# Keys spread by one VectorE instruction, PSUM banks dealt anew, and twelve of sixteen value copies on GpSimd, in a fused eight-core transformer kernel

## Chip, cores and metric

The kernel runs on 8 cores of one Trainium2 chip, as one program; each core computes half of the tokens of one of four sequences in its last stage and the whole sequence before it, with no exchange between cores. The metric is the device time in microseconds of the slowest core.

The engines are called TensorE (PE, with its weight loads as PEld), VectorE (DVE), ScalarE (ACT), GpSimd (POOL) and SyncE (SP).

## The reference, cut to what matters

Four residual blocks in a row on x of shape (4, 512, 128), each with a layer norm behind it. The third, on which the change works, is a four-layer transformer with causal linear attention of 16 heads of 8 numbers:

```python
def _causal_linear_attention(q, k, v):      # chunks of CHUNK tokens
    KV = jnp.einsum('bnchd,bnche->bnhde', k, v)
    Ks = jnp.sum(k, axis=2)
    KVcum = jnp.cumsum(KV, axis=1) - KV
    Kcum = jnp.cumsum(Ks, axis=1) - Ks
    inter = jnp.einsum('bnchd,bnhde->bnche', q, KVcum)
    den_inter = jnp.einsum('bnchd,bnhd->bnch', q, Kcum)
    scores = jnp.einsum('bnchd,bnkhd->bnhck', q, k)
    scores = jnp.where(mask, scores, 0.0)
    intra = jnp.einsum('bnhck,bnkhe->bnche', scores, v)
    den_intra = jnp.transpose(jnp.sum(scores, axis=-1), (0, 1, 3, 2))
    return (inter + intra) / (den_inter + den_intra + ATT_EPS)[..., None]
for l in range(L):                          # L = 4
    q, k, v = x @ Wq[l] + bq[l], x @ Wk[l] + bk[l], x @ Wv[l] + bv[l]
    att = _causal_linear_attention(elu(q) + 1, elu(k) + 1, v)
    y = x = ln(x + att @ Wo[l] + bo[l])
    x = ln(x + gelu(y @ W1[l] + b1[l]) @ W2[l] + b2[l])
```

The first block is a pooled attention, the second a projection with signed weights, and the fourth a mixture of eight experts.

## The kernel before

Everything is fp32. A core holds its sequence of 512 tokens as two groups of 256. The transformer is run in eight units (`UNITS`), one for each pair of a layer and a group: units 0 and 1 are layer 0, units 2 and 3 layer 1, and so on. The program is written out for each engine as a list of calls, and the order of the calls is the order of the work on that engine. Semaphores join the engines. In one turn of the loop over `u`, every engine does the attention part of unit u and the second half (first norm, projections up and down, second norm) of unit u - 1.

The attention works in eight chunks of 32 tokens a group. For a chunk, one matmul makes the scores of all 16 heads: the keys are laid out four times side by side (`keys_g`, 128 x 8 chunks x 4 x 32), each copy masked to one head out of four by a column of `same_g`, and the queries are laid out likewise in 32-row blocks (`queries_j`, four ScalarE copies). In `keys_g` three of the four copies are made by VectorE (`spread_keys`, L1006, semaphore s_kg) and the fourth by GpSimd (`spread_last_keys`, L1293, semaphore s_kp). The scores of four chunks fill one PSUM bank (`s_ps`, L433). VectorE masks them to be causal (`mask_scores`, L1034) into `probs`.

The running sums of the keys are a scan (`sum_keys`, L1012, k_sum); GpSimd multiplies them by the queries (`weigh_key_sums`, L1311, qk_sum), and TensorE adds them up by head (`denominators`, L439). The states, keys times values for a chunk, are 32x32 matmuls (`states`, L420) into columns 256 and up of the banks 1 to 4 (`kv_ps`). VectorE reads them (`prefix_states`, kv L1018) and scans them (state L1027). The values are copied to head blocks by 16 small copies (`spread_values`, L285): eight by GpSimd behind qk_sum, eight by VectorE behind the state scan. TensorE then attends in two steps into one accumulator `o_ps`: `attend_before` (L452, with the states) and `attend_within` (L462, with probs and values_g). The division (L1045), the output projection (`wo_ps`, L471) and the residual sum y1 (L1051) end the unit.

Beside it run, of unit u - 1: z1 (L886), its transposes (L480), x1T on ScalarE (L750), the projection up (`mlp_up`, L491), four GELUs on ScalarE (L766, behind a table load), the projection down (`mlp_down`, L501), of which the first half wants two of the GELUs, and the residual sum y2 (L1063). GpSimd makes the weighted residual of the first norm (`residual1`, L1316 and L1320).

Score banks were 3 and 4, so the score matmuls had to wait for VectorE's read of kv (semaphore s_kv) in both halves; `o_ps` and `wo_ps` shared bank 5. A helper `keep_clock(n)` (L329) issues n dummy matmuls with the identity, five of them behind the query projection.

Unit 1 differs: its keys and queries are projected and mapped in the turn of unit 0, so its spread of keys stands behind the division of unit 0.

## Time and profile before

| | us |
|---|---|
| median of 3 runs (lowest, highest) | 190.96 (189.75, 192.53) |
| the profiled execution | 190.28 |
| its span, slowest core (core 4) | 188.5 |
| spans of the eight cores | 185.6 to 188.5 |
| TensorE busy (matmul) | 166.9, 89% |
| VectorE busy | 146.1, 78% |
| ScalarE busy | 107.3, 57% |
| GpSimd busy | 74.4, 39% |

The span goes from the first to the last instruction of a core; the time of an execution has some 1.8 us around it. Times in the rows count from the span's start. The first two blocks fill the first 30 us, the eight units run to about 141 us, and the last second half, the final norms and the experts fill the rest. The busy time of an engine is no measure of what it costs: what counts is the chain of work, in which each instruction is followed back to what released it.

### The profile page before, as it was taken

The page shows a single profiled execution, that of the slowest core. Times are in us where ns is not written, and L with a number is a line of the kernel's source. Part 1 is how long each engine was busy: PE and PEld are TensorE (multiplying, and loading weights), DVE is VectorE, ACT ScalarE, POOL GpSimd, SP SyncE. Part 2 cuts the span into 40 slices and gives each one's busy share as a digit, 9 for nine tenths or more (in the row PEclk, how much of TensorE's full clock was granted, in tenths as well). Part 3 has the DMA queues.
Part 4 walks back from the last instruction along what each step waited for, and adds up shares of the span by engine and source line. Part 5 has one row for each costly group of instructions (what it writes and reads, how often), then busy time and mean ns, then how long its engine had stood idle before and what let it go on. Part 6 is the DMA issues. An engine that isn't in the chain of part 4 may idle for free.

```text
span 188.5 us, 6118 instructions; the slowest of 8 cores (185.6 to 188.5 us)
## 1 busy us (share of the span) xinstructions
PE 166.9 (89%) x2494; PEld 148.2 (79%) x2494; DVE 146.1 (78%) x458; ACT 107.3 (57%) x234; POOL 74.4 (39%) x169
## 2 busy tenths in 40 slices
PE   6486858699799899899899899899899999999992
PEld 6355538588798798798798798788788899999982
DVE  1388757989677987988988979979987373899954
ACT  3254343424954965956956956956936546552452
POOL 7960001751863813813814823833704334100020
PEclk9957558879999999999999999999999999999999
DMA  3999873995000000000000000000000000000000
GB/s 77 219 252 161 256 241 72 362 311 166 5 3 0 3 3 2 3 3 3 0 3 3 0 7 2 3 5 0 5 3 0 3 0 0 2 3 0 0 3 28
DMA packets 7852, 10.45 MB, mean 55 GB/s; under 512 B 1168, under 2 KB 4624, under 8 KB 7696
## 3 DMA queue, kind: packets, MB, share of 16 engines
q1 hardware_dynamic: 7824, 10.06, 19.9%
q8 instruction: 20, 0.33, 0.7%
q14 instruction: 8, 0.07, 0.1%
HBM read 9.93 MB, written 0.13 MB: 53 GB/s over the span
## 4 chain that ended last, share of the span: by engine, by line
PE 50%; DVE 33%; ACT 7%; issue 3%; DMA 3%; POOL 1%; SPq 1%; DVEq 0%; ACTq 0%
PE bank L433 8%; DVE keys_g L1006 7%; PE bank L501 7%; PE bank L550 6%; PE bank L543 5%; PE bank L452 4%; DMA x_in<-in_x 3%; PE bank L393 3%; PE bank L329 3%; PE bank L462 3%; DVE bn L878 3%; DVE k_sum L1012 2%; DVE z L886 2%; PE bank L403 2%; PE bank L439 2%
## 5 line engine op out<-in xcount | busy, mean ns | idle before, releaser
L329 PE MATMUL bank<-ident 128*128 128x128 f32 x172 | 26.8, 301 | 1.5 <-POOL ident L1244 1.5
L329 PEld LDWEIGHTS bank<-ident 128*128 128x128 f32 x172 | 24.5, 211 | 2.4 <-POOL ident L1244 1.5
L433 PEld LDWEIGHTS bank<-queries_j,keys_g 128*128 128x128 f32 x128 | 17.0, 205 | 6.3 <-DVE keys_g L1006 5.3
L433 PE MATMUL bank<-queries_j,keys_g 128*128 128x128 f32 x128 | 18.7, 293 | 3.6 <-DVE kv L1018 3.0
L285 POOL COPY values_g<-v_tm 32x64 f32<-32x64 f32 x64 | 17.4, 272 | 5.2 <-POOL qk_sum L1311 1.7
L664 ACT ACTIVATE lv<-mv,ln_eps 128x2 f32<-128x2 f32 (+1 forms) x24 | 7.1, 295 | 18.7 <-DVE mv L881 17.7
L1316 POOL TENSOR_TENSOR res<-z,rows_l 128x256 f32<-128x256 f32 x8 | 6.4, 802 | 28.3 <-DVE z L886 28.3
L851 ACT ACTIVATE hidden<-bank 128x512 f32<-128x512 f32 x16 | 9.5, 597 | 14.0 <-PE bank L543 14.0
L285 DVE COPY values_g<-v_tm 32x64 f32<-32x64 f32 x64 | 15.6, 244 | 2.0
L550 PE MATMUL bank<-we,hidden 128*128 128x128 f32 x128 | 17.1, 277 | 0.0
L543 PE MATMUL bank<-ownT,we 128*128 128x128 f32 x128 | 16.7, 276 | 0.0
L501 PEld LDWEIGHTS bank<-w,hidden 128*128 128x128 f32 x128 | 15.5, 192 | 0.9 <-ACT hidden L766 0.6
L501 PE MATMUL bank<-w,hidden 128*128 128x128 f32 x128 | 15.8, 276 | 0.2 <-ACT hidden L766 0.2
L491 PE MATMUL bank<-x1T,w 128*128 128x256 f32 x64 | 16.0, 392 | 0.0
L550 PEld LDWEIGHTS bank<-we,hidden 128*128 128x128 f32 x128 | 15.6, 192 | 0.0
L543 PEld LDWEIGHTS bank<-ownT,we 128*128 128x128 f32 x128 | 15.4, 192 | 0.0
L1006 DVE TENSOR_SCALAR keys_g<-kT,same_g 128x256 f32<-128x256 f32 x24 | 14.0, 637 | 0.0
L761 ACT ACTIVATE queries_j<-qT 32x256 f32<-32x256 f32 x32 | 13.1, 410 | 0.6
L491 PEld LDWEIGHTS bank<-x1T,w 128*128 128x128 f32 x64 | 11.5, 189 | 1.7 <-ACT x1T L750 0.2
L766 ACT ACTIVATE hidden<-bank,cols_l 128x256 f32<-128x256 f32 x32 | 12.7, 473 | 0.1
L1293 POOL TENSOR_SCALAR keys_g<-kT,same_g 128x256 f32<-128x256 f32 x8 | 4.0, 506 | 21.2 <-DVE kT L987 21.2
L1326 POOL TENSOR_TENSOR res<-z,rows_l 128x256 f32<-128x256 f32 x6 | 4.4, 726 | 19.3 <-DVE z L886 19.3
(190 smaller groups left out, 371.4 us busy)
## 6 DMA issues: line engine op xcount, KB each, us to landing
we<-in_we SPq DMA_DIRECT2D x1, 2048.0 KB, 13.8
rows_l<-in_rows_l SPq DMA_DIRECT2D x1, 1792.0 KB, 14.4
w<-in_w SPq DMA_DIRECT2D x1, 1024.0 KB, 17.7
w_qkv<-in_w_qkv SPq DMA_DIRECT2D x1, 768.0 KB, 7.5
x_in<-in_x SPq DMA_DIRECT2D x2, 128.0 KB, 4.1
w<-in_w SPq DMA_DIRECT2D x1, 256.0 KB, 5.9
w_o<-in_w_o SPq DMA_DIRECT2D x1, 256.0 KB, 15.3
rows<-in_rows SPq DMA_DIRECT2D x1, 192.0 KB, 12.6
```

What stands on the lines that cost most here:

```text
L285: return eng.tensor_copy(dst[:, :, r, :, g, :], src[:, :, :, g, :])
L329: pe.matmul(banks[bank][:, 0:128], ident[:, :], ident[:, :], start=True, stop=True)
L433: mm = pe.matmul(s_ps[i][:, k * 128:(k + 1) * 128], keys_g[:, u % 2, n, :, :], queries_j[:, u % 2, n, :, :], start=True, stop=True)
L452: pe.matmul(o_ps[q, n * C:(n + 1) * C], before, qT[q, u % 2, n * C:(n + 1) * C], start=(n == first), stop=False, skip_group_check=True)
L491: mm = pe.matmul(h_ps[f], w_1[:, layer(u), f * 128:(f + 1) * 128], x1T[:, u % 2], start=True, stop=True)
L501: mm = pe.matmul(y2_ps[:, t * 128:(t + 1) * 128], hidden[:, u % 2, f, t * 128:(t + 1) * 128], w_2[:, layer(u), f, :], start=(f == 0 and t ...
L543: mm = pe.matmul(u_ps[i % 3][:, f * 128:(f + 1) * 128], we_1[:, e, f * 128:(f + 1) * 128], ownT[:, g, :], start=True, stop=True)
L550: mm = pe.matmul(y_ps(i), h_e[:, i % 4, f * 128:(f + 1) * 128], we_2[:, i % E, f, :], start=(f == 0), stop=(f == NF - 1))
L761: act.activation(queries_j[q, u % 2, :, j, :], qT[q, u % 2].rearrange("p (n c) -> p n c", c=C), ACT.Copy).then_inc(s_qj, 1)
L766: act.activation(hidden[:, u % 2, f], h_ps[f], ACT.Gelu, bias=cols_l[:, layer(u), 6 + f:7 + f])\
L851: act.activation(h_e[:, i % 4, :], u_ps[i % 3][:, :], ACT.Gelu).then_inc(a_u, 1)
L1006: dve.tensor_scalar(keys_g[:, u % 2, :, g, :], kT[:, u % 2].rearrange("p (n c) -> p n c", c=C), same_g[:, g:g + 1], None, ALU.mult).then_i ...
```

## The change

Three things are changed in a unit's attention.

`spread_keys` is one VectorE tensor_tensor that writes the whole of `keys_g`, with the keys and the mask both read as broadcasts; GpSimd's part is gone, and with it the semaphore s_kp. It stands ahead of the running sums (`sum_keys`), no longer behind.

The score banks are 5 and 3, and `o_ps` and `wo_ps` lie in bank 4. The first half of the scores no longer waits for kv. The states now share a bank with `wo_ps`, and wait for y1 of the unit before.

GpSimd makes 12 of the 16 value copies and VectorE the last 4. Four instead of five dummy matmuls stand behind the query projection from unit 2 on.

```diff
+POOL_COPIES = 12
...
-        s_ps = [banks[3], banks[4]]
-        o_ps, wo_ps = banks[5][:, 0:T], banks[5][:, T:2 * T]
+        s_ps = [banks[5], banks[3]]
+        o_ps, wo_ps = banks[4][:, 0:T], banks[4][:, T:2 * T]
...
             def states(u):
                 pe.wait_ge(s_ktm, u + 1)
                 pe.wait_ge(s_v, u + 1)
+                if u:
+                    pe.wait_ge(s_y1, u)
...
             def scores(u, i):
-                pe.wait_ge(s_kg, 3 * (u + 1))
-                pe.wait_ge(s_kp, u + 1)
+                pe.wait_ge(s_kg, u + 1)
                 pe.wait_ge(s_qj, 4 * (u + 1))
-                pe.wait_ge(s_kv, u + 1)
+                if i:
+                    pe.wait_ge(s_kv, u + 1)
...
-                pe.wait_ge(s_vg, 8 * (u + 1))
-                pe.wait_ge(s_vd, 8 * (u + 1))
+                pe.wait_ge(s_vg, POOL_COPIES * (u + 1))
+                pe.wait_ge(s_vd, (16 - POOL_COPIES) * (u + 1))
...
-                        keep_clock(5)
+                        keep_clock(4 if u else 5)
...
             def spread_keys(u):
                 dve.wait_ge(s_k, u + 1)
-                for g in range(3):
-                    dve.tensor_scalar(keys_g[:, u % 2, :, g, :], kT[:, u % 2].rearrange("p (n c) -> p n c", c=C),
-                                      same_g[:, g:g + 1], None, ALU.mult).then_inc(s_kg, 1)
+                keys = kT[:, u % 2].rearrange("p (n c) -> p n c", c=C)
+                dve.tensor_tensor(keys_g[:, u % 2], keys.unsqueeze(2).broadcast_to([128, NC, 4, C]),
+                                  same_g[:, :].unsqueeze(1).unsqueeze(3).broadcast_to([128, NC, 4, C]), ALU.mult)\
+                    .then_inc(s_kg, 1)
...
             def spread_last_values(u):
-                for k in range(8):
-                    spread_values(dve, u, 2 + k // 4, k % 4).then_inc(s_vd, 1)
+                for k in range(POOL_COPIES, 16):
+                    spread_values(dve, u, k // 4, k % 4).then_inc(s_vd, 1)
...
+                if u < UNITS and u != 1:
+                    spread_keys(u)
                 if u < UNITS:
                     sum_keys(u)
-                    if u != 1:
-                        spread_keys(u)
...
-            def spread_last_keys(u):
...
-                for k in range(8):
+                for k in range(POOL_COPIES):
                     if k:
-                        pool.wait_ge(s_vg, 8 * u + k)
+                        pool.wait_ge(s_vg, POOL_COPIES * u + k)
                     spread_values(pool, u, k // 4, k % 4).then_inc(s_vg, 1)
...
-                if u == 1:
-                    spread_last_keys(u)
                 if u:
                     residual1(u - 1)
-                if u != 1:
-                    spread_last_keys(u)
```

On VectorE in unit 2, from the query map to the first mask, the program before has:

```order
L994 SCALAR_TENSOR_TENSOR qT<-bank,bias_one,q_min 128x256 [waits s_qm]
L1012 SCALAR_TENSOR_TENSOR k_sum<-ones,kT 128x256
L1006 TENSOR_SCALAR keys_g<-kT,same_g 128x8x32 [waits s_k]
L1006 TENSOR_SCALAR keys_g<-kT,same_g 128x8x32 x2
L1018 TENSOR_TENSOR kv<-bank,same_g_wide 128x256 [waits pe_kv]
L1027 SCALAR_TENSOR_TENSOR state<-scan_keep,kv 128x256 [waits s_kv]
L285 COPY values_g<-v_tm 32x2x4x8 x8
L1034 TENSOR_TENSOR probs<-bank,causal 128x512 [waits pe_s]
```

and the changed one, whose line numbers are a few higher:

```order
L997 SCALAR_TENSOR_TENSOR qT<-bank,bias_one,q_min 128x256 [waits s_qm]
L1009 TENSOR_TENSOR keys_g<-kT,same_g 128x1024 [waits s_k]
L1016 SCALAR_TENSOR_TENSOR k_sum<-ones,kT 128x256
L1022 TENSOR_TENSOR kv<-bank,same_g_wide 128x256 [waits pe_kv]
L1031 SCALAR_TENSOR_TENSOR state<-scan_keep,kv 128x256 [waits s_kv]
L286 COPY values_g<-v_tm 32x2x4x8 x4
L1038 TENSOR_TENSOR probs<-bank,causal 128x512 [waits pe_s]
```

The keys have moved ahead of their running sum and are one instruction of 1024 columns; four copies are left. On GpSimd in unit 2, from the first residual to the last copy, before:

```order
L1316 TENSOR_TENSOR res<-z,rows_l 128x256 [waits s_z1]
L1320 TENSOR_TENSOR res<-res,shift 128x256 [waits s_r1m,s_shift]
L1293 TENSOR_SCALAR keys_g<-kT,same_g 128x8x32 [waits s_k]
L1311 TENSOR_TENSOR qk_sum<-qT,k_sum 128x256 [waits s_q,s_ks]
L285 COPY values_g<-v_tm 32x2x4x8 [waits s_qk,s_r1,s_kp,s_v]
L285 COPY values_g<-v_tm 32x2x4x8 [waits s_vg] x7
```

and changed:

```order
L1314 TENSOR_TENSOR res<-z,rows_l 128x256 [waits s_z1]
L1318 TENSOR_TENSOR res<-res,shift 128x256 [waits s_r1m,s_shift]
L1309 TENSOR_TENSOR qk_sum<-qT,k_sum 128x256 [waits s_q,s_ks]
L286 COPY values_g<-v_tm 32x2x4x8 [waits s_r1,s_qk,s_v]
L286 COPY values_g<-v_tm 32x2x4x8 [waits s_vg] x11
```

GpSimd has lost its instruction on the keys, and has twelve copies behind qk_sum in place of eight.

## Rows read from the trace of the kernel before

**Rows 1.** Chain of waits, unit 4 and the next scores: start us, us, what.

```profile
89.20 0.63 DVE k_sum L1012
89.83 1.89 DVE keys_g L1006 x3
91.72 0.34 DVE kv L1018
...
92.19 1.13 PE bank L433 x8
93.32 0.43 PE bank L439 x2
...
97.43 0.69 PE bank L462 x50
...
106.00 1.13 PE bank L433 x8
```

**Rows 2.** Who waited for whom, 62 to 132 us: total us, times, longest.

```profile
PE bank L433 <- DVE kv L1018: 2.5, 5, 0.5
```

**Rows 3.** One stretch: its us, PE busy (instructions), granted clock, DMA share, GB/s.

```profile
90.00:104.00 14.00, 13.28 (x258) 1.00 0.01 2
```

**Rows 4.** Timeline of ScalarE and of TensorE's down projection in unit 4.

```profile
88.90 0.56 ACT L750 ACTIVATE x1T<-bank,cols_l 128x256 f32<-128x256 f32 x1
89.37 1.72 ACT L761 ACTIVATE queries_j<-qT 32x256 f32<-32x256 f32 x4
...
92.39 1.57 ACT L766 ACTIVATE hidden<-bank,cols_l 128x256 f32<-128x256 f32 x4
...
93.59 1.95 PE L501 MATMUL bank<-w,hidden 128*128 128x128 f32 x16
```

**Rows 5.** VectorE groups by form, two-input instructions: busy us, mean ns, idle before.

```profile
L1034 DVE TENSOR_TENSOR probs<-bank,causal 128x512 f32<-128x512 f32 x16 | 10.7, 676 | 0.2
...
L920 DVE TENSOR_TENSOR hidden<-hidden,keys_g 128x256 f32<-128x256 f32 x2 | 0.9, 426 | 0.6 <-ACT hidden L697 0.5
...
L1221 DVE TENSOR_TENSOR y_b<-y_b 128x128 f32<-128x128 f32 x1 | 0.3, 291 | 0.0
```

**Rows 6.** Chain and timeline of units 0 and 1 around the keys.

```profile
32.84 0.57 DVE k_sum L1012
33.41 1.24 DVE keys_g L1006 x3
...
42.91 0.79 DVE keys_g L1006 x3
...
33.57 1.08 DVE L1006 TENSOR_SCALAR keys_g<-kT,same_g 128x256 f32<-128x256 f32 x2
...
33.50 0.74 POOL L1311 TENSOR_TENSOR qk_sum<-qT,k_sum 128x256 f32<-128x256 f32 x1 [1.78 <-DVE k_sum L1012]
```

**Rows 7.** Timeline of GpSimd and VectorE in unit 4, and all copies (min/median/max ns).

```profile
88.56 0.72 POOL L1316 TENSOR_TENSOR res<-z,rows_l 128x256 f32<-128x256 f32 x1 [2.69 <-DVE z L886]
89.42 0.93 POOL L1320 TENSOR_TENSOR res<-res,shift 128x256 f32<-128x256 f32 x1
...
89.75 0.75 DVE L1006 TENSOR_SCALAR keys_g<-kT,same_g 128x256 f32<-128x256 f32 x1
...
90.81 0.75 POOL L1311 TENSOR_TENSOR qk_sum<-qT,k_sum 128x256 f32<-128x256 f32 x1
91.78 2.54 POOL L285 COPY values_g<-v_tm 32x64 f32<-32x64 f32 x8 [0.22 <-POOL qk_sum L1311]
...
L285 POOL COPY values_g<-v_tm x64: 226/229/720, 34.4 to 135.8; 32x64 f32<-32x64 f32 x64
```

**Rows 8.** Timeline of TensorE and VectorE before the key transposes in unit 4.

```profile
87.06 1.28 PE L329 MATMUL bank<-ident 128*128 128x128 f32 x10
88.17 0.38 PE L318 MATMUL bank<-ident,kT 128*128 128x128 f32 x2
...
87.88 0.60 DVE L886 TENSOR_SCALAR z<-y,mv,rs 128x128 f32<-128x128 f32 x2
```

More of the change, by code:

```diff
@@ L245, in build @@
                              "pe_z1T", "pe_h", "pe_y2", "pe_z2T"))
-        s_qe, s_ke, s_qm, s_km, s_q, s_k, s_v, s_vg, s_vd, s_kg, s_kp, s_qj, s_ktm = (
+        s_qe, s_ke, s_qm, s_km, s_q, s_k, s_v, s_vg, s_vd, s_kg, s_qj, s_ktm = (
             sem(n) for n in ("s_qe", "s_ke", "s_qm", "s_km", "s_q", "s_k", "s_v", "s_vg", "s_vd", "s_kg",
-                             "s_kp", "s_qj", "s_ktm"))
+                             "s_qj", "s_ktm"))
         s_kv, s_kc, s_st, s_ks, s_qk, s_p, s_ld, s_iT, s_att = (
@@ L323, in part0, with keep_clock @@
                 return banks[4 * g + k % 4][:, 0:T]
-            def keep_clock(n, bank=4):
+            def keep_clock(n, bank=5):
                 for _ in range(n):
@@ L1289, in block_residual @@
                 pool.tensor_tensor(res[:, g], x2[:, g], over_tiles(rows0[:, 0, :]), ALU.add).then_inc(s_res, 1)
-            def spread_last_keys(u):
-                pool.wait_ge(s_k, u + 1)
-                pool.tensor_scalar(keys_g[:, u % 2, :, 3, :], kT[:, u % 2].rearrange("p (n c) -> p n c", c=C),
-                                   same_g[:, 3:4], 1.0, ALU.mult, ALU.mult).then_inc(s_kp, 1)
             def spread_first_values(u):
                 pool.wait_ge(s_v, u + 1)
-                pool.wait_ge(s_kp, u + 1)
                 pool.wait_ge(s_qk, u + 1)
@@ L1347, in _ @@
             for u in range(UNITS):
-                if u == 1:
-                    spread_last_keys(u)
                 if u:
                     residual1(u - 1)
-                if u != 1:
-                    spread_last_keys(u)
                 weigh_key_sums(u)
                 spread_first_values(u)
-                pool.wait_ge(s_vg, 8 * (u + 1))
+                pool.wait_ge(s_vg, POOL_COPIES * (u + 1))
                 if u < G:
```

## The prediction

> **What bounds the kernel now.** I read the chain that ended last first. A unit (one group of 256 tokens in one layer) takes 13.8 us (106.00 - 92.19), and units 2 to 7 repeat one pattern; unit 4 stands for them [rows 1]. From the query map on, the chain runs on VectorE (k_sum 0.63, three keys_g 1.89, kv 0.34), then changes to TensorE with the first score matmuls at 92.19 and stays there until the attention output at 97.43. So of the work around the change, VectorE's stretch from 89.20 to 91.72 + 0.34 = 92.06 is on the path, and its later work (value copies, masks) is not. The list of waits says what is held up: TensorE's first score matmuls idle about 0.5 us in each of five units until VectorE's kv [rows 2]. TensorE was thus ready at 92.19 - 0.5 = 91.7, while the keys were ready at 91.72: the wait for kv is the last, and the keys stand close behind it.
>
> The granted clock is 1.00 in this stretch, the 2.4 GHz level [rows 3].
>
> **ScalarE stands next.** Next to the path, ScalarE makes x1T, the four query copies, a table load and the four GELUs, each right behind the other from 88.90 on [rows 4]. The GELUs start at 92.39; four take 1.57, one 0.47, so they follow each other every 0.37, and the second ends at 92.39 + 0.37 + 0.47 = 93.23. The down projection (L501) needs two of them. In the trace it starts at 93.59, TensorE being busy before it. A hand-over takes up to 0.13 (kv ends at 92.06, L433 starts at 92.19 [rows 1]); half of it is my lower bound. So its earliest start is 93.29 to 93.36, only 0.23 to 0.30 before 93.59.
>
> **The keys.** Three tensor_scalar of 128x256 on VectorE and one on GpSimd become one tensor_tensor of 128x1024. No row has it. Two-input instructions take 291 ns for 128 columns, 426 for 256, 676 for 512 [rows 5]: (676 - 291)/384 = 1.00 ns a column, so 426 + 768 x 1.00 = 1.19 us, less some 0.08 by which VectorE's records overlap: 1.1 to 1.2, I take 1.15. From below, the three old ones without company took 0.79 in unit 1 [rows 6], and the sum cannot be below that if one pass does four quarters at no more than the old rate; from above, a start behind the whole of a GpSimd instruction adds up to 0.93 [rows 7], 2.1 in all.
>
> In units 2 to 7 the old three took 1.89. The rows show why: the first starts at 89.75 and lasts 0.75, its end 0.15 behind the end of GpSimd's L1320 (89.42 + 0.93 = 90.35) [rows 7]; the last ends at 91.72, 0.16 behind GpSimd's qk_sum (90.81 + 0.75 = 91.56). Each stood behind one GpSimd instruction. The Trainium skill, page "SBUF — State Buffer", section "SBUF: two separate sides", says that the two engines share a port pair that one of them holds for a whole instruction, and that a VectorE instruction with two SBUF inputs takes it as well, against a GpSimd instruction that reads SBUF. These rows agree for tensor_scalar. By that rule the new instruction can be held up too, and holds GpSimd up in turn; the second rival prices it.
>
> New order: the query map ends at 89.19; keys 1.15, with a wait of some 0.1 for GpSimd's L1316, which ends at 89.28: ready at 90.45. TensorE is ready only at 91.7, so this wait is gone and there is 1.2 us to spare. k_sum then ends at 91.1, or 91.7 if it waits for L1320; kv, state and the copies come behind it. The second scores wait for kv, at about 92.1, but run after 95.
>
> **The sum for a unit.** Scores could start 0.5 us earlier, or 0.6 with the dummy matmul that goes (below). The denominators, behind qk_sum at 91.85 to 92.5, take 0.44 [rows 1] and end at about 93.0. The down projection then waits for the second GELU: gain 0.23 to 0.30, I take 0.25. Here I choose: most of the 0.5 comes back as a wait for ScalarE. From there on TensorE's path is unchanged: down projection, second scores, attend, output, next unit. 6 x 0.25 = 1.50 us saved.
>
> One of five dummy matmuls goes in units 2 to 7. Ten records take 1.28, the next instruction starts 1.11 after the first [rows 8]: 0.22 for one. The key transposes (L318) start at 88.17, so up to 0.2 earlier now. But x1T, on ScalarE's chain, also waits for the transposes of z1, whose second half VectorE has ready only at 87.88 + 0.60 = 88.48. Bounds 0 and 0.1 a unit; I take 0.04, 0.25 in all.
>
> **Unit 1** makes its keys in a quiet place: three in 0.79, on the path, with the query map and the residual sum behind them [rows 6]. One at 1.15 costs 0.36. Unit 1 shows no wait of the scores for kv (the five of [rows 2] are later units), so nothing comes back. Bounds 0 and 0.45.
>
> **Unit 0** has k_sum, keys, then the norm whose result TensorE awaits. Before, k_sum and keys take 0.57 + 1.24 [rows 6], one of the three keys stretched by qk_sum: two took 1.08 where the undisturbed take 0.53. Now keys 1.15 + k_sum 0.57, and qk_sum (0.74) begins 0.1 behind k_sum, upon the second half of the norm, which is the same kind of instruction: it is held up by about 0.46 instead. 0.57 + 1.15 + 0.46 - 1.81 = +0.37, I take 0.32, since the first half of the norm may slip in before. Bounds -0.1 and +0.5.
>
> **Value copies and banks.** Eight VectorE copies become four; they lie in front of the first mask, whose result is wanted only by the attend (L462, on the chain at 97.43), so nothing is won there, except some 0.1 in unit 7, where the mask delays the residual sum (not counted). GpSimd loses one keys instruction (0.52) and gains four copies. Eight took 2.54, 0.32 each; twelve take 3.8. They start at 92.1 to 92.7 and end at 95.9 to 96.5; TensorE wants them at 97.43 - 0.25 = 97.2 [rows 1, 7]. Hidden, by 0.7 to 1.3. The new wait of the state matmuls for y1 asks for what VectorE has made before z1, on which the matmuls ahead of them wait anyway: no cost. The other banks let the first scores go without kv, which is counted; otherwise they cost nothing.
>
> **Sum.** -1.50 - 0.25 + 0.36 + 0.32 = -1.07 us. The profiled execution took 190.28 (its span 188.5, 1.8 around it): 189.2. It lies 0.7 below the median of the three runs, 190.96, and inside their spread of 189.75 to 192.53. A measurement of this kernel tells about 2% from no change, 3.8 us; this is 0.6%.
>
> **Rivals.**
> ScalarE does not hold the down projection, because its chain comes forward with the transposes and GELU hands over faster. Then each unit gains what the wait was plus the dummy, 0.5 + 0.2: 6 x 0.7 = 4.2, less 0.68: 186.8. For it: the wait is there in each unit. Against it: ScalarE's chain has no gap from 88.90 on [rows 4], and the query map at 89.19 does not move. Chance 0.08.
>
> The port is held against the new instruction. GpSimd's two residual instructions come first, keys start at 90.3 and end at 91.5, k_sum ends at 92.1, qk_sum at 92.9, the denominators start at 93.05 and end at 93.5. The down projection starts at about 93.5: gain 0.1 a unit, 6 x 0.1 = 0.6, less 0.68: 190.4. For it: L1316 is running when the keys are issued. Against the full price stands the gap of 0.14 between L1316 and L1320 [rows 7], which lets VectorE in. Chance 0.15. The rule of the Trainium skill named above, that the first to start has the pair, would decide it by that gap.
>
> GpSimd's twelve copies become the wait (the slower side). They start at 92.6 and are wanted at 97.2; from a mean of 0.38 us a copy they decide. The mean was 0.32, the middle one 0.229, the longest 0.72 [rows 7]. At 0.45 they end at 98.0, which is 0.8 behind 97.2, so 0.6 a unit over before: 6 x 0.6 + 0.68 = +4.3: 194.6. Against it: four fewer VectorE copies run beside them. Chance 0.05.
>
> The rest, 0.72, is my forecast.
>
> **How the numbers follow.** Likeliest: 189.2. With the unit's gain between 0.1 and 0.5 and the costs of units 0 and 1 between their bounds, the case runs from 187.0 to 190.4; the spread of runs adds up to 0.8 above. 187.2 to 191.2. Faster by over 2% needs nearly all of the first rival: 0.05. Slower by over 2% is the third: 0.05. Within 2%: 0.90.
>
> **What would show it.** Right: keys_g once a unit at 1.1 to 1.3 us; the first scores without a wait for kv; a new wait of the down projection for ScalarE's hidden of 0.3 to 0.6 us; a unit of 13.5 to 13.6 us; unit 1 later by 0.36; the last value copy on GpSimd before 96.6 in unit 4's time. Wrong: keys_g of 2 us (port), the attend waiting for values_g (third rival), or a down projection that starts with no wait for hidden (first rival); a granted clock below 1.00 after 48 us would upset all of it.

## The result

The changed kernel takes 191.43 us (median of 20 runs, 190.32 to 192.97), the kernel before 190.87 beside it (20 runs): a ratio of 1.0047, 95% interval 1.0026 to 1.0068. The ratio and the means over cores below leave out the slow runs, in which the cores of one die show a lower clock than the others, so the ratio is not the quotient of the two medians. By the ratio the change is 0.9 us slower, where 1.1 us faster was forecast; the range ended at 191.2. The loss is small, but it has the other sign.

The profiled execution of the changed kernel took 192.97, its span 191.3 on the slowest core. The spans and granted clocks by core, and the page's line on the clock over the span:

```profile
core 2: 188.4 us, clock 0.953
core 3: 188.7 us, clock 0.935
core 4: 189.5 us, clock 0.944
...
core 6: 187.9 us, clock 0.954
core 7: 191.3 us, clock 0.927
```

```profile
PEclk9957658879889999999999999999999999999978
```

In the profiled execution of before, no core was below 0.946. The mean over the eight cores is 187.3 us at clock 0.959 before (30 runs, taken beside experiments 1, 2, 3 and 5), and 188.1 at 0.946 after (20 runs; standard error 0.1). This mean over cores is the finer measure here, since the time itself is that of whichever core is unlucky; the experiments below are read with both. "The clock fell" means below that a core's granted clock went to 0.50, the 1.2 GHz level, for a stretch.

**The unit got shorter, in the way that was forecast.** Core 0, which keeps its clock in units 1 to 7, shows the residual sum that ends the attention (y1), once a unit, on VectorE:

```profile
58.08 0.42 DVE L1055 TENSOR_TENSOR y<-bank,res 128x256 f32<-128x256 f32 x1 [0.80 <-PE bank L474]
...
126.19 0.42 DVE L1055 TENSOR_TENSOR y<-bank,res 128x256 f32<-128x256 f32 x1 [0.80 <-PE bank L474]
```

Five units take 126.19 - 58.08 = 68.11. The same two rows of before:

```profile
57.65 0.42 DVE L1051 TENSOR_TENSOR y<-bank,res 128x256 f32<-128x256 f32 x1 [0.80 <-PE bank L471]
...
126.83 0.42 DVE L1051 TENSOR_TENSOR y<-bank,res 128x256 f32<-128x256 f32 x1 [0.80 <-PE bank L471]
```

That is 69.18, so a unit is 0.21 shorter (0.29 was forecast). Unit 7 is 0.28 shorter (13.69 from y1 to y1 instead of 13.97), so the six units gain 1.35 in all. The list of waits of core 0, 62 to 132 us, has lost the line of [rows 2] and has the new one that was expected:

```profile
PEld bank L504 <- ACT hidden L769: 3.1, 5, 0.7
```

The down projection now waits for the GELU. In unit 4 of core 4 the timeline, which answers to [rows 4, 7], shows the keys, GpSimd beside them, ScalarE, and TensorE:

```profile
89.71 1.25 DVE L1009 TENSOR_TENSOR keys_g<-kT,same_g 128x1024 f32<-128x1024 f32 x1
90.88 1.21 DVE L1016 TENSOR_TENSOR_SCAN k_sum<-ones,kT 128x256 f32<-128x256 f32 x1
...
89.15 0.73 POOL L1314 TENSOR_TENSOR res<-z,rows_l 128x256 f32<-128x256 f32 x1 [2.77 <-DVE z L889]
90.03 1.52 POOL L1318 TENSOR_TENSOR res<-res,shift 128x256 f32<-128x256 f32 x1
...
93.02 3.65 POOL L286 COPY values_g<-v_tm 32x64 f32<-32x64 f32 x12
...
92.99 1.57 ACT L769 ACTIVATE hidden<-bank,cols_l 128x256 f32<-128x256 f32 x4
...
92.04 1.05 PE L436 MATMUL bank<-queries_j,keys_g 128*128 128x128 f32 x8
93.88 2.05 PE L504 MATMUL bank<-w,hidden 128*128 128x128 f32 x16 [0.23 <-ACT hidden L769]
97.75 0.76 PE L465 MATMUL bank<-probs,values_g 128*32 128x32 f32 x64
```

The one keys instruction takes 1.25 here (1.11 on the chain of unit 0); the three before took 1.89 [rows 1]. The port is shared in turns, as the second rival had it: GpSimd's L1318 takes 1.52 instead of 0.93 [rows 7], and k_sum then 1.21 instead of 0.63, yet in this unit neither delays TensorE. Twelve copies end at 96.67, 1.1 before the attend at 97.75. ScalarE's chain did not move against y1.

**Units 0 and 1 and the tail took it back.** TensorE on core 4 in unit 1, from the transposes of z1 on, after:

```profile
45.84 0.58 PE L483 MATMUL bank<-ident,z 128*128 128x128 f32 x2 [0.64 <-DVE z L889]
47.48 0.75 PE L423 MATMUL bank<-v_tm,keys_tm 32*32 32x32 f32 x64 [1.06 <-ACT keys_tm L758]
48.16 3.31 PE L494 MATMUL bank<-x1T,w 128*128 128x256 f32 x8
```

and before:

```profile
46.51 0.59 PE L480 MATMUL bank<-ident,z 128*128 128x128 f32 x2 [0.31 <-DVE z L886]
48.15 0.75 PE L420 MATMUL bank<-v_tm,keys_tm 32*32 32x32 f32 x64 [1.06 <-ACT keys_tm L755]
48.83 1.99 PE L491 MATMUL bank<-x1T,w 128*128 128x256 f32 x8
```

TensorE waits 0.64 + 1.06 instead of 0.31 + 1.06, and the same eight matmuls then take 3.31 instead of 1.99. Three stretches of the same core after; the first column behind the busy times of PE, PEld, DVE, ACT and POOL is the granted clock:

```profile
46.00:48.00 2.00, 0.94 (x63) 0.66 (x64) 0.70 (x2) 1.90 (x5) 1.74 (x2) 1.00 0.00 0
48.00:50.00 2.00, 2.00 (x33) 1.63 (x21) 1.59 (x5) 1.50 (x3) 1.75 (x5) 0.67 0.05 12
50.00:52.00 2.00, 2.00 (x8) 1.73 (x7) 0.57 (x3) 1.13 (x4) 1.57 (x7) 0.50 0.00 0
```

The chain runs through these matmuls, so unit 1's y1 comes 15.1 to 15.2 after unit 0's on each such core (15.23 on core 4), against 13.56 where the clock holds: 1.67 lost. It fell there on five of eight cores, before on none. Then, in the expert part near the end, TensorE on core 4 runs

```profile
180.84 1.05 PE L572 MATMUL bank<-ffn,kT 32*128 32x8 f32 x8
181.83 2.08 PE L553 MATMUL bank<-we,hidden 128*128 128x128 f32 x8
```

where the last row took 1.16 before. The clock falls behind two groups of matmuls of eight columns, on five cores, before on none. From y1 of unit 6 to the end of the span those five cores take 62.2 in the mean, the other three 61.4: some 0.8.

### The profile page after: what moved, and what is told of

Its sections match the earlier page's. It is cut to its first block, busy times and chain, and to the rows that moved or that the text cites. A ratio compares the mean times of both kernels' runs of the same rounds, so it can differ in the third digit from the quotient of the medians.

```text
span 191.3 us, 6047 instructions; the slowest of 8 cores (187.9 to 191.3 us)
## 1 busy us (share of the span) xinstructions
PE 170.8 (89%) x2482; PEld 150.2 (79%) x2482; DVE 138.3 (72%) x410; ACT 108.0 (56%) x234; POOL 81.2 (42%) x193
## 4 chain that ended last, share of the span: by engine, by line
PE 55%; ACT 21%; DVE 14%; DMA 3%; issue 3%; POOL 1%; SPq 1%; DVEq 0%; ACTq 0%
PE bank L504 8%; PE bank L553 7%; ACT queries_j L764 6%; PE bank L330 6%; PE bank L436 5%; PE bank L546 5%; ACT L817 5%; PE bank L455 4%; DMA x_in<-in_x 3%; ACT hidden L769 3%; PE bank L394 3%; PE bank L319 3%; PE bank L465 3%; DVE bn L881 3%; ACT x1T L753 2%
## 5 line engine op out<-in xcount | busy, mean ns | idle before, releaser
L286 POOL COPY values_g<-v_tm 32x64 f32<-32x64 f32 x96 | 24.7, 257 | 6.4
L330 PE MATMUL bank<-ident 128*128 128x128 f32 x160 | 25.5, 303 | 1.5 <-POOL ident L1248 1.5
L330 PEld LDWEIGHTS bank<-ident 128*128 128x128 f32 x160 | 23.4, 215 | 2.4 <-POOL ident L1248 1.5
L436 PEld LDWEIGHTS bank<-queries_j,keys_g 128*128 128x128 f32 x128 | 18.1, 210 | 1.4 <-issue 0.8
L504 PEld LDWEIGHTS bank<-w,hidden 128*128 128x128 f32 x128 | 15.1, 191 | 4.4 <-ACT hidden L769 4.4
L1314 POOL TENSOR_TENSOR res<-z,rows_l 128x256 f32<-128x256 f32 x8 | 6.4, 803 | 27.7 <-DVE z L889 27.7
L1309 POOL TENSOR_TENSOR qk_sum<-qT,k_sum 128x256 f32<-128x256 f32 x8 | 5.8, 725 | 26.9 <-DVE k_sum L1016 26.9
L494 PE MATMUL bank<-x1T,w 128*128 128x256 f32 x64 | 17.2, 414 | 0.0
L1038 DVE TENSOR_TENSOR probs<-bank,causal 128x512 f32<-128x512 f32 x16 | 10.8, 677 | 4.7 <-PE bank L436 4.5
L769 ACT ACTIVATE hidden<-bank,cols_l 128x256 f32<-128x256 f32 x32 | 12.7, 474 | 1.3 <-PE bank L494 1.3
L1318 POOL TENSOR_TENSOR res<-res,shift 128x256 f32<-128x256 f32 x8 | 10.6, 1322 | 1.1
L1391 POOL TENSOR_TENSOR own_b<-own_b,probs 128x128 f32<-128x128 f32 x3 | 1.4, 455 | 21.4 <-ACT probs L873 21.1
```

The lines of the kernel that those rows point to most:

```text
L286: return eng.tensor_copy(dst[:, :, r, :, g, :], src[:, :, :, g, :])
L330: pe.matmul(banks[bank][:, 0:128], ident[:, :], ident[:, :], start=True, stop=True)
L436: mm = pe.matmul(s_ps[i][:, k * 128:(k + 1) * 128], keys_g[:, u % 2, n, :, :], queries_j[:, u % 2, n, :, :], start=True, stop=True)
L494: mm = pe.matmul(h_ps[f], w_1[:, layer(u), f * 128:(f + 1) * 128], x1T[:, u % 2], start=True, stop=True)
L504: mm = pe.matmul(y2_ps[:, t * 128:(t + 1) * 128], hidden[:, u % 2, f, t * 128:(t + 1) * 128], w_2[:, layer(u), f, :], start=(f == 0 and t ...
L769: act.activation(hidden[:, u % 2, f], h_ps[f], ACT.Gelu, bias=cols_l[:, layer(u), 6 + f:7 + f])\
```

## The experiments

Fifteen kernels, in four sets: 1, 2, 3 and 5; then 4, 6, 7 and 8; then 9 to 12; then 13 to 15. The sets ran on three chips, each beside runs of before, which stands at 187.3 to 187.4 and 0.958 to 0.959 in every one. "Low, unit 1" and "low, tail" count the cores of the profiled execution whose clock fell there (by "tail" the expert part near the end is meant); core mean and clock are over the timed runs.

| kernel | ratio (95%) | core mean | clock | low, unit 1 | low, tail |
|---|---|---|---|---|---|
| before | 1 | 187.3 | 0.959 | 0 | 0 |
| the change | 1.0047 (1.0026-1.0068) | 188.10 | 0.946 | 5 | 5 |
| 1 change, 3 more dummies in unit 1 | 0.9997 (0.9964-1.0030) | 187.04 | 0.952 | 0 | 1 |
| 2 change, old keys in unit 1 | 1.0011 (0.9974-1.0047) | 187.42 | 0.949 | 2 | 3 |
| 3 banks alone | 0.9981 (0.9951-1.0010) | 186.77 | 0.954 | 0 | 3 |
| 4 copies alone | 1.0027 (0.9995-1.0058) | 187.55 | 0.952 | 5 | 0 |
| 5 keys alone | 1.0072 (1.0041-1.0103) | 188.37 | 0.947 | 5 | 2 |
| 6 banks and copies | 0.9991 (0.9967-1.0016) | 186.59 | 0.950 | 3 | 2 |
| 7 change, norm first in unit 0 | 1.0051 (1.0026-1.0077) | 188.48 | 0.944 | 8 | 5 |
| 8 before, 2 fewer dummies in unit 1 | 1.0020 (0.9994-1.0047) | 187.51 | 0.957 | 1 | 0 |
| 9 banks, unit 1 filled | 0.9926 (0.9898-0.9954) | 186.18 | 0.957 | 0 | 3 |
| 10 banks, units 0 and 1 filled | 0.9917 (0.9887-0.9946) | 186.35 | 0.960 | 0 | 3 |
| 11 the same, tail filled too | 0.9914 (0.9886-0.9942) | 186.36 | 0.963 | 0 | 0 |
| 12 change, units 0 and 1 filled | 0.9937 (0.9906-0.9968) | 186.34 | 0.960 | 0 | 3 |
| 13 as 11, with the copies | 0.9949 (0.9915-0.9983) | 185.66 | 0.963 | 0 | 0 |
| 14 as 12, tail filled too | 0.9947 (0.9915-0.9978) | 186.31 | 0.963 | 0 | 0 |
| 15 change, tail filled | 1.0047 (1.0020-1.0074) | 188.09 | 0.950 | 6 | 0 |

In experiments 10, 12, 13 and 14 one core each fell between 40 and 50 us behind a stall that the last section tells of; it is not counted in the table.

### Which part costs: experiments 1, 2, 3 and 5

The theory: the later z1 of unit 1 lets TensorE idle longer and the clock falls. The rival: the keys cost their own time and the clock is chance. Experiment 1 puts work into the gap:

```diff
                 if u == 1:
-                    keep_clock(8)
+                    keep_clock(11)
```

> The changed kernel with eleven dummy matmuls in place of eight in unit 1, behind the key transposes; nothing else differs. In the changed kernel TensorE stands idle 0.64 us before the transposes of z1 in unit 1 (0.31 before the change), and five of eight cores then show a granted clock of 0.5 to 0.7 between 47 and 52 us, none before the change. Clock theory: the longer idle brings the lower clock; with 0.66 us of dummies in it the clock stays at 1.00 there on all or nearly all cores, the projection up of unit 1 takes 1.9 us in place of 3.2, and the time falls by 1 to 1.7 us against the changed kernel: 0.998 to 0.999 of the kernel before, at least below 1.001. Rival (the clock falls for another reason, such as the place in time): still about half of the cores at half clock there, time as the changed kernel, 1.004 to 1.006.

The ratio is 0.9997, the core mean 1.06 below the change, and no core fell in unit 1. Core 0 of this run, TensorE in unit 1:

```profile
44.28 2.40 PE L330 MATMUL bank<-ident 128*128 128x128 f32 x20
46.66 0.58 PE L483 MATMUL bank<-ident,z 128*128 128x128 f32 x2
...
48.98 1.99 PE L494 MATMUL bank<-x1T,w 128*128 128x256 f32 x8
```

The wait for z is filled and the eight matmuls take 1.99. Three dummy matmuls, of no use to the result, give 1.06, not far from the 1.35 that the change gains in units 2 to 7.

Experiment 2 gives unit 1 its three short VectorE instructions back, and GpSimd's one:

```diff
             def spread_keys(u):
...
+                if u == 1:
+                    for g in range(3):
+                        dve.tensor_scalar(keys_g[:, u % 2, :, g, :], keys, same_g[:, g:g + 1], None, ALU.mult)\
+                            .then_inc(s_kg, 1)
+                    return
```

> The changed kernel, but unit 1's keys made as before the change (three tensor_scalar on VectorE, one on GpSimd). Clock theory: z1 of unit 1 is ready 0.34 us earlier, TensorE's idle before its transposes is 0.31 again, the clock stays at 1.00 between 46 and 52 us on nearly all cores, and 0.34 + 1.0 to 1.7 us are won against the changed kernel: 0.995 to 0.999 of the kernel before. Rival (only the length of the instruction counts): 0.34 us won, ratio about 1.003, with the low clock as before in half of the cores.

Core mean 0.68 below the change. The six cores on which TensorE waits 0.31 again keep their clock; on the two that fell it had waited 0.92 and 0.38. Of the two experiments the first is the proof; what stands behind experiment 8 tells why the second is weaker.

Experiments 3 and 5 make one part of the change alone in the kernel before: the banks with their two waits, and the keys ahead of their sums (GpSimd's keys instruction goes too).

```diff
-        s_ps = [banks[3], banks[4]]
-        o_ps, wo_ps = banks[5][:, 0:T], banks[5][:, T:2 * T]
+        s_ps = [banks[5], banks[3]]
+        o_ps, wo_ps = banks[4][:, 0:T], banks[4][:, T:2 * T]
...
-                pe.wait_ge(s_kv, u + 1)
+                if i:
+                    pe.wait_ge(s_kv, u + 1)
```

> The kernel before with the banks dealt anew alone (scores 5 and 3, output in 4, first scores no longer wait for kv, states wait for y1). Theory that ScalarE's second GELU is next in line: the first scores start with the keys, 0.3 to 0.4 us earlier, the down projection 0.2 to 0.3 earlier with a small wait for hidden; 6 x 0.15 to 0.25 = 0.9 to 1.5 us won, ratio 0.992 to 0.996, and no low clock in unit 1. Rival (the keys instruction gave the 0.2 us a unit, the banks nothing): unit as before, ratio 0.999 to 1.001.

```diff
-                for g in range(3):
-                    dve.tensor_scalar(keys_g[:, u % 2, :, g, :], kT[:, u % 2].rearrange("p (n c) -> p n c", c=C),
-                                      same_g[:, g:g + 1], None, ALU.mult).then_inc(s_kg, 1)
+                keys = kT[:, u % 2].rearrange("p (n c) -> p n c", c=C)
+                dve.tensor_tensor(keys_g[:, u % 2], keys.unsqueeze(2).broadcast_to([128, NC, 4, C]),
...
+                if u < UNITS and u != 1:
+                    spread_keys(u)
                 if u < UNITS:
                     sum_keys(u)
```

> The kernel before with the one VectorE keys instruction ahead of the running sums alone (banks, copies and dummies as before). Theory: kv ends 0.2 to 0.3 us earlier in a unit, so the scores gain 0.2; units 0 and 1 lose 0.34 each and unit 1 shows the low clock on some cores, since TensorE is idle 0.64 us before z1's transposes: ratio 1.000 to 1.006. Rival (the low clock comes with the banks or the missing dummy): ratio 0.997 to 1.000 and a clock of 1.00 in unit 1.

Banks alone: steps of 13.57 and 13.69 in turn, as in the whole change (before 13.77 and 13.93), and a core mean 0.5 below before. The ratio of 0.9981 missed the expected 0.992 to 0.996: unit 7 stays at 13.96, and three cores fell in the tail. Keys alone: steps of 13.53 to 13.57 and 13.78, nearly as good, and yet 1.0072, the highest ratio of all: its units 0 and 1 pay, and five cores fall in unit 1. The two parts are two cures for one wait; together they are worth what either is.

### Copies, order and idle time: experiments 4, 6, 7 and 8

```diff
+POOL_COPIES = 12
...
-                for k in range(8):
-                    spread_values(dve, u, 2 + k // 4, k % 4).then_inc(s_vd, 1)
+                for k in range(POOL_COPIES, 16):
+                    spread_values(dve, u, k // 4, k % 4).then_inc(s_vd, 1)
```

Experiment 4 is this in the kernel before, experiment 6 this with the banks of experiment 3.

> The kernel before with the value copies alone changed: twelve on GpSimd, four on VectorE. Theory that copies are off the path in units 2 to 7: steps of 13.78 and 13.93 us between the residual sums y1, as before. In unit 0 VectorE's copies are on the path only where the clock is at 1.00 (one core of the profile before showed them in its chain); there up to 0.9 us less, elsewhere nothing. Ratio 0.998 to 1.001. Rival (GpSimd's longer row of copies delays the attend or takes the port): steps above 13.9, ratio over 1.004.

> The kernel before with the banks and the value copies as in the changed kernel, and its keys, order and dummies as before. Theory: the banks give all of the gain in units 2 to 7 (steps of 13.57 and 13.69), the copies take VectorE's four off the path in unit 0, and none of the costs of the one keys instruction is paid; no low clock in unit 1. Ratio 0.993 to 0.998, below both kernels. Rival (the gain needs the one keys instruction): steps of 13.78 and 13.93, ratio 1.000.

In units 2 to 6 the copies are worth nothing: experiment 4 has the steps of before. In unit 7 they are worth 0.27 once the banks are dealt anew: its step is 13.96 in experiment 3 and 13.69 in experiment 6 (with the old banks 13.97 and 13.93). In unit 0 they are worth 1.0 us, but only on a core whose clock is high there. From the second norm statistics (bn of y_b) to y1, unit 0 takes 11.75 before and 10.71 with twelve copies; on cores whose clock fell between 33 and 41 us it takes 12.2 with either, since TensorE is then the later one. In experiments 4 and 6 it was just the cores that had come early, five and three, whose clock fell in unit 1: the copies let unit 0 gain 1.0 and unit 1 lose 1.7. Experiment 6 thus missed its expectation of 0.993 to 0.998 and of no low clock in unit 1.

Experiment 7 moves the norm that TensorE awaits in unit 0 ahead of the sums, in the changed kernel:

```diff
                 if u < UNITS and u != 1:
                     spread_keys(u)
-                if u < UNITS:
-                    sum_keys(u)
                 if u == 0:
                     norm0(5)
+                if u < UNITS:
+                    sum_keys(u)
```

> The changed kernel with one move on VectorE in unit 0: the norm of the last block's second group ahead of the running sums of the keys, so that qk_sum on GpSimd cannot stand in its way. Theory: the two tensor_scalar of that norm take 0.5 in place of 0.96 us and start 0.6 earlier, TensorE's transposes come 1.0 us earlier after the keys. 0.5 to 1.0 us won against the changed kernel, ratio 0.999 to 1.002, with the low clock in unit 1 as before on about half of the cores. Rival (unit 0's start is set elsewhere): nothing won, 1.004 to 1.006.

The norm's two halves are back at 0.60, and unit 0 takes 11.87 from bn of y_b to y1 on all cores, none of which falls there. The change takes 12.7 to 12.9 on the seven cores whose clock falls in unit 0 and 11.69 on core 6, whose clock doesn't: what is gained is the clock, and the new order itself costs 0.18. All of it is lost again. TensorE now comes to z1 early, waits 1.89 for it instead of 0.64, and its clock falls on all eight cores: the next step is 14.9 to 16.3. Core 4, VectorE, GpSimd and TensorE:

```profile
40.10 1.35 DVE L995 TENSOR_SCALAR q_min<-q_exp 128x256 f32<-128x256 f32 x1
...
39.05 2.25 POOL L1285 TENSOR_TENSOR shift<-rows_l 128x512 f32<-128x512 f32 x1
...
44.05 0.58 PE L483 MATMUL bank<-ident,z 128*128 128x128 f32 x2 [1.89 <-DVE z L889]
```

A q_min that usually takes 0.28 takes 1.35 until GpSimd's sum of 512 columns is through, and that sum itself takes 2.25 instead of 1.3.

Experiment 8 takes two dummies out of the kernel before (`keep_clock(8)` to `keep_clock(6)` in unit 1), to see whether the idle time alone makes the clock fall.

> The kernel before with six dummy matmuls in place of eight in unit 1, nothing else. TensorE's idle before the transposes of z1 grows from 0.31 to about 0.75 us without any of the change's edits. Clock theory: about half of the cores show a granted clock of 0.5 to 0.7 for some 3.4 us between 46 and 54 us, and their step from the first y1 to the second is 15.2 in place of 13.56 us: ratio 1.002 to 1.007. Rival (the low clock comes with VectorE's or GpSimd's new work): clock 1.00 in unit 1, ratio 1.000.

It doesn't. TensorE waits 0.76 to 0.87 on every core, longer than on seven of the change's eight, and one core falls. Core 4, which does not:

```profile
44.62 0.59 PE L480 MATMUL bank<-ident,z 128*128 128x128 f32 x2 [0.87 <-DVE z L886]
46.26 0.75 PE L420 MATMUL bank<-v_tm,keys_tm 32*32 32x32 f32 x64 [1.06 <-ACT keys_tm L755]
46.94 1.99 PE L491 MATMUL bank<-x1T,w 128*128 128x256 f32 x8
```

So the theory in its simple form, the longer the wait the more cores fall, has failed. Over experiments 2 to 8, 15, the change and before, a wait for z of 0.31 let the clock fall on none of 24 cores, 0.42 on none of 6, 0.44 on all 8 that had it (experiments 4 and 6), 0.64 on 15 of 23, 0.76 to 0.87 on 1 of 8, 1.89 on all 8; single cores fell at 0.38, 0.92 and 1.09. The wait's length does not decide alone.

The same traces show what else does. On a core, the times at which the granted clock rises or falls are points of one even beat that runs through the whole execution (to within 0.01 us). So for every core one can reckon where the next point of its beat lay, whether the clock changed there or not. With waits of 0.38 to 1.09, the clock fell on all 27 cores on which a point came 1.9 to 3.15 us behind the start of z1's transposes, and on none of the 21 on which it came elsewhere. Cores 3 and 0 of the change both waited 0.64: on core 3 the point came 2.8 behind the start, and the clock fell; on core 0 it came 0.8 behind, and it held. In experiment 8 one core had its point in that stretch, the one that fell. Both conditions count: in experiment 1, where the wait is filled, three cores have their point 2.8 to 3.15 behind the start and keep their clock. Of the 24 cores with a wait of 0.31 (before has six, experiment 2 six), none had a point there, so it is not shown whether a wait as short as that would have held the clock at such a moment.

### Holding the clock: experiments 9 to 15

Experiments 9 to 11 add, to the banks of experiment 3, dummies in unit 1, in unit 0 and in the tail; 12 and 14 do the same to the change.

```diff
                 if u == 1:
-                    keep_clock(8)
+                    keep_clock(9)
                 if u:
                     norm1_to_features(u - 1)
+                if u == 1:
+                    keep_clock(4)
...
-                    keep_clock(4, 5)
+                    keep_clock(8, 5)
                     norm_to_features(5, 2).then_inc(p_x2, 1)
-                    keep_clock(0)
+                    keep_clock(2)
...
                     taken_to_tokens(0)
+                    pe.matmul(banks[4][:, 384:512], ident[:, :], ident[:, :], start=True, stop=True)
...
+                    pe.matmul(banks[4][:, 384:512], ident[:, :], ident[:, :], start=True, stop=True)
                     taken_to_tokens(1).then_inc(pe_wt, 1)
```

The first hunk is experiment 9, with the second it is 10, with the third 11. The changed kernel needs `keep_clock(11)` in place of the 9. (The second dummy of the tail stands ahead of its group of eight-column matmuls, not behind it.)

> The kernel before with the new banks, and in unit 1 one dummy matmul more behind the key transposes and four behind those of z1, where TensorE stood idle 0.31 to 0.44 and 1.06 us. Theory (clock falls in unit 1 only when TensorE idles there): clock 1.00 between 44 and 54 us on all eight cores, steps of 13.57 and 13.69 us in the later units; ratio 0.995 to 0.998, as the banks alone or a little less. Rival (dummies add to the path): first step over 13.7 us.

> The kernel before with the new banks, unit 1's added dummies, and in unit 0 four dummies more before and two behind the transposes of x. Theory: the half clock between 33 and 41 us, on 24 of the 32 cores of the first kernels, goes or becomes rare, worth up to 0.5 us to a core; ratio 0.992 to 0.997 and the mean span of all cores below 186.6 us. Rival (the low clock there has other reasons): 33 to 41 us as before, ratio as the run without them.

> The same with two more dummies of 128 columns in the last stage, one behind each group of eight matmuls of eight columns with which the experts' weights are laid out (179 to 182 us). In kernels with the new banks 20 of 48 cores fell to half clock at 179 to 184 us. Theory (the eight-column matmuls leave too little work for the clock): no core falls there any more; 0.45 us paid, 0.3 us won on average, up to 0.8 on the slowest core: ratio within 0.002 of the run without them. Rival (it is chance of when the chip looks): two to four cores of eight still fall.

> The changed kernel with the same dummies in units 0 and 1 (eleven behind the key transposes of unit 1). With the clock held this shows what the keys instruction, the copies and the missing dummy cost by themselves against the banks alone. Theory: nothing won by them in units 2 to 7, 0.34 us lost in unit 0 and 0.34 in unit 1: 0.5 to 0.9 us above the run with the banks alone and the same dummies, ratio 0.997 to 1.001. Rival (they win something that the clock hid): at or below that run.

All of them beat both kernels, and 9 and 10 came out a little better than expected. Experiment 9 is 0.9926; the fills of unit 0 and of the tail raise the clock from 0.957 to 0.963 but no longer move the core mean. In unit 0 VectorE's copies then set the end, 11.75 on all but one core of experiment 10 and on all of 11. In the tail the fill costs what it brings: on core 4 of experiment 11 the clock stays high where it had fallen,

```profile
180.00:182.00 2.00, 1.65 (x13) 1.44 (x13) 1.66 (x7) 1.49 (x6) 0.91 (x2) 1.00 0.00 0
182.00:184.00 2.00, 1.41 (x12) 1.22 (x10) 1.82 (x8) 1.07 (x5) 0.46 (x2) 1.00 0.00 0
```

and the two dummies cost every core some 0.35. Experiment 12 was expected 0.5 to 0.9 above experiment 10 and is level with it. The reason was argued from the chain and then tested, in the last set: 13 is experiment 11 with twelve copies, 14 is experiment 12 with the tail filled, 15 the change with nothing but the tail filled.

> Banks, fills in units 0 and 1, two dummies in the tail, and twelve copies on GpSimd, with the old four keys instructions. If the four copies that leave VectorE shorten unit 0 by 0.5 to 0.8 on cores whose clock is high there, the mean over the cores is 0.3 to 0.7 us below that of the same kernel with eight copies (186.36): 185.7 to 186.1, ratio 0.988 to 0.991. If the copies are worth nothing: 186.3, ratio 0.991 to 0.992.

> The changed kernel with the clock held in units 0 and 1 and in the tail. It differs from the run before it in the keys (one instruction in place of four, ahead of the sums) and in two more dummies in unit 1. If the keys cost 0.34 in each of units 0 and 1 as predicted, and the banks had already taken the unit's wait, the mean over the cores is 0.5 to 0.8 above that run: ratio 0.003 to 0.004 higher. If the keys cost nothing where the clock is held, both are equal to 0.2 us.

> The changed kernel with nothing but the two dummies in the tail. If the low clock of the tail costs 0.75 us on the cores that have it (5 of 8 in the profiled run of the changed kernel) and is gone here, the mean over the cores is 0.3 to 0.5 below 188.10, and unit 1 still falls on 3 to 6 cores: ratio 1.002 to 1.003. If the tail's low clock is paid off elsewhere (ScalarE late anyway), the time stays at 1.0047.

With the clock held the copies are worth 186.36 - 185.66 = 0.70 in the core mean, and the keys cost 186.31 - 185.66 = 0.65 (with two dummies more in unit 1, and one fewer in each later unit): the two cancel. Unit 0 shows both without scatter, from bn of y_b to y1: 11.75 with eight copies (experiment 11, all cores), 10.72 with twelve (13, all cores), 11.70 with twelve and the new keys (12, all cores). The path of experiment 11, core 4, and of experiment 13, core 4, in the chain of waits:

```profile
37.22 0.03 issue
37.25 0.66 DVE values_g L285
37.90 0.03 issue
37.93 1.20 DVE values_g L285
39.13 0.03 issue
39.16 1.30 DVE probs L1040 x2
```

```profile
37.39 0.89 PE bank L437 x8
38.28 0.43 PE bank L394 x2
38.72 1.00 PE bank L456 x56
39.71 0.71 PE bank L466 x50
40.42 0.02 issue
40.44 0.42 DVE attT L1052
```

In the first VectorE's copies lead to the masks and so to the attend; in the second TensorE runs through. The copies bring 1.0 in unit 0 and 0.27 in unit 7, more than the 0.70; the stalls told of below take some of it back (from y1 of unit 0 to y1 of unit 1 it is 14.45 in the mean of the profiled cores of experiment 13, and 13.61 in 11). The core mean of 13 is as expected; its ratio is not (0.988 to 0.991 was expected), and that of 14 is not above it. Experiment 15 missed its expectation: the tail is clean on all cores and the core mean is the change's own, 188.09. The dummies' 0.35 on eight cores and the 0.8 they save on five nearly cancel in the profiled executions (a gain of 0.16 for the mean), and the timed runs show 0.0 with an error of 0.15. So the low clock of the tail is a part of the loss, but none that this fill wins back.

The kernel of experiment 13 has the lowest core mean, 1.6 us below before, yet its time is no better than that of 9 to 11. Its slowest core decides, and five of its cores stall in unit 1 with nothing to wait for. Core 2:

```profile
40.24 1.95 PE L330 MATMUL bank<-ident 128*128 128x128 f32 x16
44.13 0.49 PE L330 MATMUL bank<-ident 128*128 128x128 f32 x2 [1.94 <-issue]
```

## Why the prediction was wrong

**Right.** The wait for kv was the last one and ScalarE stood next; the keys take 1.1 to 1.25; GpSimd's twelve copies are hidden in units 2 to 7; the wait of the state matmuls for y1 costs nothing. None of the three rivals set the time.

**Sizes.** A unit gained 0.21 instead of 0.29. Of the 0.25 for the down projection, 0.1 is lost again: behind the new wait its sixteen matmuls take 2.05 instead of 1.95 [rows 4]; why was not tested. The dummy's 0.04 was about 0: x1T did not come earlier against y1, and experiment 3, which keeps the fifth dummy, has the same steps. The ends of the range were also added up wrongly: with a unit's gain of 0.1 to 0.5 and the stated bounds of units 0 and 1, the case runs from 187.2 to 190.6, not from 187.0 to 190.4. And the forecast stands on one execution of 190.28, which is 0.6 below the median of before beside the change; on that median the range would have held 191.43, with the wrong sign all the same.

**The failed step** is the one on units 0 and 1: "One at 1.15 costs 0.36" and "I take 0.32". The instruction's own cost was met. From the change's steps: k_sum, keys and norm took 2.67 in unit 0 (core 4's chain) instead of 2.33, that is 0.34; in unit 1 the keys took 1.13 instead of 0.79, again 0.34. What was missing is what stands behind it: "nothing comes back" was said of the wait for kv, and who idles while z1 is late was not asked. TensorE does, 0.33 longer, and its clock then fell on five of eight cores at 1.67 us each. The term of +0.36 for unit 1 thus measured 0.34 + 5/8 x 1.67 = 1.4 in the mean over cores. The tail, which had no term at all, added 5/8 x 0.8 = 0.5 in the profiled execution. With these the sum comes out: -1.35 + 0.34 + 0.34 + 1.04 + 0.5 = +0.9, beside 0.8 in the core mean. The prediction kept this for its last clause ("a granted clock below 1.00 after 48 us would upset all of it") without a price or a chance. It had the rows for it: the page of before shows that the program spends dummies on the clock, and removing or delaying work between them is an edit of the clock too. With eight cores the slowest decides. Core 7 was it here, and fell in both places; the other four that fell in unit 1 had come to y1 of unit 0 at 43.0 to 43.7, ahead of the 44.5 to 45.5 of those that held, so not every fall counts in full.

**Value copies.** "Nothing is won there" holds in units 2 to 6. It fails in unit 0, where eight VectorE copies were on the path of a core with a high clock, and in unit 7, where some 0.1 was named and not counted and the runs show 0.27. I read the copies in unit 4 alone.

**A cancelling cost.** On a core with a high clock the keys cost 0.98 in units 0 and 1 together, not 0.68: in unit 1 they meet GpSimd's shift sum. Core 6 of the changed kernel:

```profile
41.07 1.67 DVE L1009 TENSOR_TENSOR keys_g<-kT,same_g 128x1024 f32<-128x1024 f32 x1
...
40.39 1.26 POOL L1285 TENSOR_TENSOR shift<-rows_l 128x512 f32<-128x512 f32 x1
```

The sum ends at 41.65, and 41.65 + 1.1 = 42.75 is where the keys end. The Trainium skill, page "SBUF — State Buffer", section "SBUF: two separate sides", says that a VectorE instruction with two SBUF inputs and a GpSimd instruction that reads SBUF exclude each other for the whole of the one that starts first. By that rule the end is 42.75, and the row has 41.07 + 1.67 = 42.74: the trace agrees. I had applied it to units 2 to 7, where nothing hangs on it, and not to unit 1, where it does.

**The count with the clock held.** Experiment 12, the change at the mean clock of before (0.960 against 0.959), has a core mean 187.36 - 186.34 = 1.02 below before; the forecast was 1.07. The agreement is partly luck: the copies' gain, the keys' larger cost, the fills' own time and the stalls of the next section are all in it.

**Which cores fall, and what stays open.** The Trainium skill, page "TensorE: Matmul & The Clock Gate", section "What's actually happening", says that what watches TensorE runs on freely and does not restart with the kernel. By that the same idle time would meet it at different moments on different cores. The traces agree: with a wait of 0.64 the clock fell on the 15 cores whose beat had a point 2.8 to 3.15 us behind the start of z1's transposes, and held on the 8 where it came 0 to 0.8 behind. The tail goes by the same beat: in the kernels without its dummies, the clock fell on all 30 cores with a point 0.89 to 1.52 us behind the start of the second group of eight-column matmuls, and on none of the other 74. So it is a matter of moment that the tail falls more often with the new banks (19 of 48 cores in the change and experiments 1, 2, 3, 6 and 7) than with the old (2 of 32 in the kernel before and experiments 4, 5 and 8): with the old, only those two cores had a point there. How far the change of the moments comes from the length of the units, and whether before would hold its clock in unit 1 at a worse moment, stays open.

## What to carry to other kernels

Where a program holds TensorE's clock with dummy matmuls, count the idle time of TensorE around every edit, in the first units as well as in the steady ones, and price a fall: here 1.67 us against 0.34 of direct cost. Whether a short wait lets the clock fall depends on the moment too, so a kernel that holds its clock in one execution may owe it to its timing, and any edit ahead moves the moment. Two changes that remove the same wait pay once; try each alone, since the cheaper one may be free (the banks) and the other not (the keys). On eight cores, read the mean over cores beside the slowest, and read each stage on a core with a high clock and on one with a low clock: the path differs.

## What the runs showed that I had not expected

In the tail TensorE has no wait, and yet its granted clock falls: ahead of the fall it ran two groups of eight matmuls of eight columns with one group of 128 columns between them. With two more matmuls of 128 columns beside those groups it fell on none of 32 cores (experiments 11, 13, 14 and 15), although ten of them had a point of the beat where all others fell.

With the fills of unit 0, TensorE stops among the dummies of unit 1 for up to 2.3 us with no semaphore to wait for, as the row of core 2 above shows: for 0.4 to 0.8 us on three and four cores in experiments 10 and 11, and on four to five cores for 0.7 to 2.3 in 12 to 14; on none in experiment 9 and in the change. Some cores stop in the same way in the attend of unit 0, two of experiment 3 for 1.05 and 1.44. One core's clock falls behind such a stall in experiments 10, 12, 13 and 14.

The DMA transfers tell what TensorE stops for. One of a core's DMA queues is marked "instruction" and brings program code. Between 31 and 60 us, all kernels together have 27 such stalls of 0.3 us and more; each ends 1.3 to 1.7 us behind the end of a transfer on it: on core 2 of experiment 13 that transfer ends at 42.7 and TensorE goes on at 44.13. On most of the cores with long stalls, input transfers were still running. Core 5 of experiment 13, with transfers as late, did not stall; it came to unit 0's y1 at 44.51 itself, where the others came at 40.1 to 42.5. That TensorE had run ahead of its code is read from these times; no run moved the transfers to test it.
